# A graph network's first edge groups: sixteen more buffers for gathered rows, in memory that lies idle early on

**Trace summary.** The page is one execution under the profiler, slowest core; times in us unless marked ns, Lnnn a source line. Parts: engine busy times, 40 slices in busy tenths (PEclk is TensorE's granted clock), DMA queues, the critical chain, the costliest instruction groups (busy, mean ns, idle before and its releaser), DMA issues.

```text
span 2495.2 us, 27610 instructions
## 1 busy us (share of the span) xinstructions
PE 1678.4 (67%) x7831; PEld 1180.3 (47%) x7831; DVE 1240.1 (50%) x4096; ACT 1003.6 (40%) x1499; POOL 1537.2 (62%) x1506
## 2 busy tenths in 40 slices
PE   7514674878878774539887777777546777777733
PEld 4213342545555453427665444544335565656633
DVE  4988983988766542213255555553223232233244
ACT  4300001445656651336645554564323343344400
POOL 0373886766666666365666666666466666666663
PEclk9755666998988996779988987988867887788775
DMA  6301222333333442446643333444534454455521
GB/s 202 110 24 33 65 64 67 108 98 119 128 132 132 135 143 83 154 146 195 213 144 113 121 132 111 137 139 146 168 122 139 151 166 149 146 176 157 157 76 37
DMA packets 164847, 314.28 MB, mean 126 GB/s; under 512 B 34816, under 2 KB 85120, under 8 KB 164692
## 3 DMA queue, kind: packets, MB, share of 16 engines
q1 hardware_dynamic: 113096, 210.74, 24.6%
q0 software_dynamic: 47936, 98.12, 14.2%
q10 hardware_dynamic: 3660, 3.60, 0.6%
HBM read 206.52 MB, written 105.80 MB: 125 GB/s over the span
## 4 chain that ended last, share of the span: by engine, by line
PE 37%; issue 20%; DVE 14%; another core or an unknown queue 11%; ACT 7%; POOL 5%; DMA 4%; DVEq 1%; ACTq 1%; SPq 1%
PE psD L970 10%; POOL ring L724 5%; PE psRB L888 4%; PE psB L970 4%; PE psGR L888 4%; DMA aring<-a_dram 3%; PE psY L764 3%; PE psT L986 3%; ACT afull L1046 3%; ACT afull L1070 2%; DVE S L1347 2%; PE psT L764 2%; DVE V L1398 2%; PE psY L986 1%
## 5 line engine op out<-in xcount | busy, mean ns | idle before, releaser
L724 POOL DMA_INDIRECT ring<-ytab,idxc x1498 | 1534.2, 1024 | 922.9 <-issue 419.3
L970 PE MATMUL psD<-afull,xs 128*128 128x512 f32 (+1 forms) x1666 | 619.9, 495 | 233.9 <-issue 95.4
L970 PEld LDWEIGHTS psD<-afull,xs 128*128 128x128 f32 (+1 forms) x1666 | 345.3, 218 | 345.4 <-issue 161.7
L1347 DVE TENSOR_SCALAR S<-iota,relc,wc 128x128 f32<-128x128 f32 x1498 | 418.9, 362 | 154.3 <-remote 126.2
L1046 ACT ACTIVATE afull<-aring 128x1024 fp32r<-128x1024 f16 (+1 forms) x350 | 345.8, 1032 | 356.2 <-remote 150.9
L888 PE MATMUL psGR<-S,ring 128*128 128x128 f32 x1480 | 244.7, 313 | 87.1 <-issue 69.7
L888 PE MATMUL psRB<-S,ring 128*128 128x128 f32 x1516 | 241.4, 306 | 74.4 <-issue 63.3
L1397 DVE TENSOR_SCALAR V<-iota,recs 128x128 f16<-128x128 f16 x588 | 158.4, 269 | 256.3 <-remote 104.7
L888 PEld LDWEIGHTS psGR<-S,ring 128*128 128x128 f32 x1480 | 231.4, 227 | 111.2 <-issue 97.0
L888 PEld LDWEIGHTS psRB<-S,ring 128*128 128x128 f32 x1516 | 228.5, 220 | 91.0 <-issue 75.2
L1070 ACT ACTIVATE afull<-psT 128x512 fp32r<-128x512 f32 x295 | 170.4, 593 | 203.1 <-remote 95.7
(11 more groups left out here) (197 smaller groups left out, 1505.4 us busy)
## 6 DMA issues: line engine op xcount, KB each, us to landing
aring<-a_dram SPq DMA_DIRECT2D x168, 512.0 KB
a_dram<-aring SPq DMA_DIRECT2D x108, 512.0 KB
ytab<-yst SPq DMA_DIRECT2D x144, 256.0 KB
ring<-ytab,idxc POOLq DMA_INDIRECT x1498
hrows<-yst SPq DMA_DIRECT2D x96, 64.0 KB
xst<-hrows SPq DMA_DIRECT2D x24, 256.0 KB
xst<-in_x SPq DMA_DIRECT2D x12, 256.0 KB
yst<-in_x SPq DMA_DIRECT2D x11, 256.0 KB
```

The costliest lines, as they stand in the source:

```text
L724: e.indirect_dma_start(ring[0:m, at:at + P], None, Y[li % 2], bass.IndirectOffsetOnAxis(ap=idxc[0:m, t:t + 1], axis=0)).then_inc(s_ring[n ...
L970: last = e.matmul(bank[:], xs[0:m, s, i, :], a, start=(i == 0 and s == 0), stop=(i == NB - 1 and s == 1))
L1347: last = e.tensor_scalar(S[:, n % NS, i, :], iota[:], relc[:, t:t + 1], wc[:, t:t + 1], ALU.is_equal, ALU.mult)
```

**Timings so far.**

| | us |
|---|---|
| median of 3 runs | 2501.36 (2485.82 to 2506.95) |
| the profiled execution | 2497.03, span 2495.2 |
| TensorE matmul busy | 1678.4 (67%) |
| VectorE busy | 1240.1 (50%) |
| ScalarE busy | 1003.6 (40%) |
| GpSimd busy | 1537.2 (62%), nearly all of it 1498 gathers |
| mean granted TensorE clock | 0.805 of full |

**Reference program.**

```python
def _rgcn_conv(x, edge_index, edge_type, W, root, bias):
    src, dst = (edge_index[0], edge_index[1])
    x_src = x[src]
    out = x @ root + bias
    for r in range(N_REL):                       # 4
        mask = (edge_type == r).astype(x.dtype)
        s = jax.ops.segment_sum(x_src * mask[:, None], dst, num_segments=N_NODES)
        c = jax.ops.segment_sum(mask, dst, num_segments=N_NODES)
        mean = s / jnp.maximum(c, 1.0)[:, None]
        out = out + mean @ W[r]
    return out
h = x
for l in range(N_LAYERS - 1):                    # N_LAYERS = 3
    h = jax.nn.relu(_rgcn_conv(h, edge_index, edge_type, weights[l], roots[l], biases[l]))
h = _rgcn_conv(h, edge_index, edge_type, weights[-1], roots[-1], biases[-1])
out = _layernorm(x + h)
```

**Patch.** In the first layer, groups 9 to 24 no longer wait for a ring buffer. They go to sixteen other places: twelve in the node features' staging area `xn` (it is read in the preparation, and its memory is used again by `afull` and `aring`), four in the staging buffers `yst` of the table's stores. Each place has its own semaphore. From group 25 on the ring is used as before. The first dense piece's copy into `afull` and the next table's first store wait until group 25 is consumed; `schedule` knows of the new buffers and places no dense piece C earlier than that. The gathers that GpSimd issues ahead of its branch are 25 groups in place of 9.

```diff
-def schedule(pl, R):
+def schedule(pl, R, first):
...
             n = len(arrive)
-            if n >= NS or (n >= R and n - R >= len(eaten)):
+            if n >= NS:
                 return False
-            pool = max(pool, eaten[n - R] if n >= R else 0.0) + ntile[n] * gather
+            before = n - R
+            if li == 0:
+                before = -1 if n < first else n - first if n < first + R else n - R
+            if before >= len(eaten):
+                return False
+            pool = max(pool, eaten[before] if before >= 0 else 0.0) + ntile[n] * gather
             arrive.append(pool + land)
             return True
...
-            elif nx and (free or nx[0] != "G") and (n == NS or (nx[0] == "X" and not li) or due <= pe):
+            elif nx and (free or nx[0] != "G") and (nx[0] != "C" or li or n >= min(first, NS)) and (n == NS or (nx[0] == "X" and not li) or due <= pe):
...
-    layers = schedule(pl, R)
+    SPARE = NB * P // 512 + YS
+    FIRST = R + SPARE
+    layers = schedule(pl, R, FIRST)
...
+        s_spare = [sem(f"s_spare{i}") for i in range(SPARE)]
...
+        place_of = lambda n: n if n < R else (n - FIRST) % R
+        spare_of = lambda n: n - R if R <= n < FIRST else None
+        before_of = lambda n: n - FIRST if n < FIRST + R else n - R
+        NXN = SPARE - YS
...
-        AHEAD = min(R, sbase[1])
+        AHEAD = min(FIRST, sbase[1])
+
+        def landed(n):
+            return s_ring[place_of(n)] if spare_of(n) is None else s_spare[spare_of(n)]
+
+        def rows_at(n, i, m):
+
+            s = spare_of(n)
+            if s is None:
+                at = place_of(n) * 512 + i * P
+                return ring[0:m, at:at + P]
+            if s < NXN:
+                return xn[0:m, 4 * s + i, :]
+            return yst[0:m, s - NXN, i * P:(i + 1) * P]
 
         def gather(e, n):
             li, g = sgroups[n]
-            if n >= R:
-                e.wait_ge(q["s_pe"], n - R + 1)
+            if n >= FIRST:
+                e.wait_ge(q["s_pe"], before_of(n) + 1)
             for i, t in enumerate(tiles[g]):
                 m = rows_of[t]
-                at = (n % R) * 512 + i * P
-                e.indirect_dma_start(ring[0:m, at:at + P], None, Y[li % 2],
+                e.indirect_dma_start(rows_at(n, i, m), None, Y[li % 2],
                                      bass.IndirectOffsetOnAxis(ap=idxc[0:m, t:t + 1], axis=0)
-                                     ).then_inc(s_ring[n % R], 16)
+                                     ).then_inc(landed(n), 16)
...
+            if n == NB:
+                e.wait_ge(q["s_pe"], FIRST)
             e.activation(yst[0:bw[k], n % YS, 0:NR * D], y_bank(li, k)[0:bw[k], :], ACT.Copy).then_inc(q["s_yev"], 1)
...
                             e.wait_ge(q["s_vio"], 1)
+                            e.wait_ge(q["s_pe"], FIRST)
```

More of the change, by code:

```diff
@@ L712, in rgcn_kernel @@
         for n, (_, g) in enumerate(sgroups):
-            ring_total[n % R] += 16 * len(tiles[g])
-            ring_need[n] = ring_total[n % R]
-        AHEAD = min(R, sbase[1])
+            if spare_of(n) is None:
+                ring_total[place_of(n)] += 16 * len(tiles[g])
+                ring_need[n] = ring_total[place_of(n)]
+            else:
+                ring_need[n] = 16 * len(tiles[g])
+        AHEAD = min(FIRST, sbase[1])
[9 more added lines that the diff above has]
+            return yst[0:m, s - NXN, i * P:(i + 1) * P]
         def gather(e, n):
             li, g = sgroups[n]
-            if n >= R:
-                e.wait_ge(q["s_pe"], n - R + 1)
+            if n >= FIRST:
+                e.wait_ge(q["s_pe"], before_of(n) + 1)
             for i, t in enumerate(tiles[g]):
                 m = rows_of[t]
-                at = (n % R) * 512 + i * P
-                e.indirect_dma_start(ring[0:m, at:at + P], None, Y[li % 2],
+                e.indirect_dma_start(rows_at(n, i, m), None, Y[li % 2],
                                      bass.IndirectOffsetOnAxis(ap=idxc[0:m, t:t + 1], axis=0)
-                                     ).then_inc(s_ring[n % R], 16)
+                                     ).then_inc(landed(n), 16)
         def gpsimd_engine(e):
@@ L883, in pe_fast @@
                         o = sum_cols(e, li, it)
-                        e.wait_ge(s_ring[n % R], ring_need[n])
+                        e.wait_ge(landed(n), ring_need[n])
                         for i, t in enumerate(tiles[g]):
                             m = rows_of[t]
-                            at = (n % R) * 512 + i * P
-                            last = e.matmul(o, ring[0:m, at:at + P], S[0:m, n % NS, i, :],
+                            last = e.matmul(o, rows_at(n, i, m), S[0:m, n % NS, i, :],
                                             start=(i == 0), stop=(i == len(tiles[g]) - 1))
@@ L1664, in general @@
                 for n in range(AHEAD):
-                    e.wait_ge(s_ring[n], ring_need[n])
+                    e.wait_ge(landed(n), ring_need[n])
                 e.wait_ge(q["s_yev"], NB)
```

**Forecast.** GpSimd bounds 222 to 413 us, TensorE and VectorE's fixed order 413 to 918 us. Head start 23 to 28 us (partly lost), dense work 25 to 35 later, tail 40 back: net 15 saved, 2501 - 15 = 2486 us, range 2458 to 2512.

**After the run.** Run time went up by 1.0%.

The changed kernel takes 2525.29 us (median of 10 runs, 2515.64 to 2535.05), the kernel before 2500.25 us (median of 10): a ratio of 1.010, 95% interval 1.0074 to 1.0127. It is slower, by 1.0%. The profiled execution took 2520.43 us, with a span of 2518.6 us.

The account below looks back on a forecast made before the run.

Parts of the forecast that it names:

- The stop of 41.57 us goes, and the head start is worth 15 to 18 tiles: First layer, from 180.8 us: GpSimd's idle wait for TensorE disappears, giving 15 to 18 more tiles, four groups.
- One gather was held: First layer: the VectorE scan that held a gather for 10.62 us returns at 189 us, inside the former stop.
- That is worth 23 to 28 us: First layer: the extra tiles, at the later rate of 1.54 us per gather, are worth 23 to 28 us, not all reaching the end.
- The dense work ends 25 to 35 us later, and the tail returns 40: First layer: dense work ends perhaps 25 to 35 us later; the gather-only tail, 918 to 1028 us, loses 40 us.
- eleven more groups: First layer: the new order puts about eleven more groups ahead of the dense work; real gathers are some seven short.
- 5 to 25, 15 likeliest: Whole kernel: net time saved in us, giving 2486 us.
- The new order makes TensorE wait for rows: Rival, early stretch: TensorE waits, VectorE-bound binning slips 60 us, time about 2520 us; slower by over 1% given 0.10.

**Why the prediction was wrong.**

**The main cause.** The change let GpSimd gather without a stop, one gather every 1.25 us, from 227 to 295 us, and while it did so TensorE and VectorE hardly issued anything: TensorE was busy for 14.8 of the 77 us from 226 to 303 us, against 56.1 before, with one product about every 2.8 us. The first binning product moved from 231.0 to 292.8 us, and the last dense result from 918.3 to 1028.4 us. That it is the pace, and not the places, was tested by slowing the gathers with a short clear by GpSimd after each (the pause): the extra places with the old order of instructions took 1.0126 of the time of the kernel before without the pause and 1.0036 with it, and TensorE was then busy for 53.6 of the same 77 us. In the changed kernel itself the pause brought the ratio from 1.0100 to 1.0053 (1.0023 to 1.0083) and TensorE to 39.6 of the 77 us, so it gave back about half of the loss. What the other half is, the new order, the price of the pause or the crawls that came after it, was not separated. In all four runs with a pause a crawl began some 14 to 37 us after the pause had ended.

**"The stop of 41.57 us goes, and the head start is worth 15 to 18 tiles": right, and too low.** 58 gathers had been issued by 222 us instead of 36, 22 more, and 116 by 300 us instead of 83. By 413 us the lead was gone: 162 against 160, as GpSimd then stood waiting for TensorE. One gather was held for 10.33 us beside VectorE's scan of 10.37 us, as forecast. The Trainium skill's "DMA: Bandwidth & Descriptors", section "SWDGE vs HWDGE vs iDMA", says that GpSimd writes the descriptors of its transfers into SBUF and that VectorE locks it out there in its two-port mode. The held gather fits such a lock; whether the scan runs in that mode no row shows.

**"That is worth 23 to 28 us": the step that failed.** The prediction took a gather as costing GpSimd's time and no one else's, so that gathers issued sooner were time saved. With the old order, the extra places alone took 1.0126 of the time of before, a loss of about 32 us in place of that gain. Only with the pause in both kernels did the places save about 20 us (0.992).

**"The dense work ends 25 to 35 us later, and the tail returns 40": right in sign, both far too small.** The last dense result came 110 us later (918.3 to 1028.4 us), and the tail returned 78 us. The forecast counted eleven more groups ahead of the dense work; it was sixteen (46 instead of 30 before the first dense piece), and the crawl came on top. The sum was unsound as well: 40 less 25 to 35 gives 5 to 15 us saved, and how much of the 23 to 28 us went into "5 to 25, 15 likeliest" isn't said. Measured, 110 less 78 is 32 us lost.

**"The new order makes TensorE wait for rows": the rival named, and a part of it.** The prediction put 2520 us on TensorE standing before rows while the binning behind them is pushed back. With the new order and the old nine buffers the kernel took 1.0053 of the time of before (1.0027 to 1.0079), about half of the loss. But that kernel crawled as well, at 286 to 320 us, so how much of it is the order's waits was not separated: with places and pause, new and old order (1.0053 and 1.0036) can't be told apart. In the changed kernel's slow stretch itself TensorE waited 54 us on "issue" and 7 us on a releaser that the trace doesn't name, and none was put down to rows. So the rival's 2520 us was nearly the right time mostly for another reason, which is luck.

**What stays open.** By which path the gathers hold the other engines back is not in the trace. The Trainium skill's "SBUF — State Buffer", section "SBUF: two separate sides", says that transfers and engines use separate ports and can't slow each other; whatever path it is, TensorE's issue did slow while GpSimd issued, which the pause shows. Its "Runtime: NRT & Kernel Launch", section "Instruction fetch mechanics", has instructions fetched by transfers in blocks of 256, mostly hidden. One late block would leave one gap, I reason; the trace shows gaps of mostly 2.4 us between 18 products. Its instruction queues moved no block between 224 and 331 us, and TensorE was back at its pace from 307 to 311 us without one. The stop after that ended at 330.4 us, about a microsecond before the next block, so a share of instruction fetching in it is neither shown nor excluded. A kernel whose gathers keep a pause through the whole first layer wasn't run, so that the change would gain with all crawls gone is an inference.

**What to carry to other kernels.**

Before giving a prefetcher more buffers, look at what the waits on the old buffers did: here they also broke up the stream of gathers, and without that the consumers slowed down. In a profile, look for stretches where one engine issues transfers at a fixed smallest pitch while others sit idle on "issue" or on waits with no owner, and test it by slowing that engine alone. And where an order is fixed ahead of time by modelled clocks, more buffers in the model rearrange everything behind it; change buffers and order one at a time.

**What the runs showed of the hardware that wasn't expected.**

Long unbroken runs of gathers, issued by GpSimd every 1.25 us, went with stretches in which every other engine nearly stopped: in the kernel before 24 in a row, at 384 to 420 us (TensorE busy for 8.4 of 36 us), in the changed one 55, at 226 to 303 us (14.8 of 77), and in the kernel with places, old order and pause 29, after the pause had ended, at 580 to 615 us (0 of 35). Spread to a median of 1.6 us by a short clear, the same gathers left TensorE busy for 53.6 of the 77 us with the old order and 39.6 with the new. How many in a row it takes was not measured; the changed kernel's stop at 311 to 330 us came with shorter runs. The state keeps itself up, it seems, though no run tests that: in the kernel before a gather took up to 3.25 us beside VectorE's binning (from 222 to 340 us) and 0.94 us undisturbed, and an idle VectorE no longer slows them. In these traces it ended some microseconds after GpSimd had run out of places: with the last gather of the run starting at 622.8 us in the kernel before with the pause, TensorE was back at 630.5 us.
